# Low halves by GpSimd and DMA, high halves copied by VectorE, and a new order on each engine, in an iterated convolution on eight cores

## The diff under test

- All eight low halves are subtracted by GpSimd, and their shifted copies are made by DMA. VectorE copies the high halves alone, one group at a time.
- The inverse of the channel sum stays in PSUM, and the normalisation reads it there.
- Group 0 of strip A's ratios is shifted by DMA like the other three; ScalarE copies strip B's alone.
- TensorE's nine steps are parted into those on the high half and those on the low one, each with its own wait; all engines get a new order; semaphores are kept by strip; Ln and Exp can be issued apart.
- The strips are named by a constant CUT, which is 7, so their sizes stay. The buffers of the last stage (the MLP) are laid out anew, with the same transfers.

```diff
-            def shift_high(it, s):
-                dve.wait_ge(hi_ready, rank(it, s, 0) + 1)
-                shift(s, 0, slice(0, 1)).then_inc(hi_both, 1)
-
-            def low_part(it, s, g):
-                high, low = (h_even[:, g, part, h_slots(s), 2:2 + W] for part in range(2))
-                dve.wait_ge(hi_ready, rank(it, s, g) + 1)
-                dve.tensor_tensor(low, h_plane(s, g), high, ALU.subtract).then_inc(lo_ready[s], 1)
+            def shift_high(it, s, g):
                 a, e = H_CUT[s], H_CUT[s + 1]
+                dve.wait_ge(hi_ready[s], nth(it, g))
+                dve.tensor_copy(h_odd[64:128, g, 0, a:e, 2:2 + W], h_even[0:64, g, 0, a:e, 2:2 + W])
+                dve.tensor_copy(h_odd[0:64, g, 0, a + 1:e + 1, 2:2 + W], h_even[64:128, g, 0, a:e, 2:2 + W])\
+                    .then_inc(hi_both[s], 1)
...
             def channel_inverse(it, s):
-                inverse(norm_seed_rank(it, s), s, H_STRIP, EPS * H_SCALE)
+                total, seed_of_it = sum_bank(s, h_size(s)), norm_strip(norm, s, h_size(s))
+                dve.wait_ge(norm_seed_ready, norm_seed_rank(it, s) + 1)
+                step(dve.scalar_tensor_tensor(total, total, -EPS * H_SCALE, seed_of_it, ALU.add, ALU.mult))
+                step(dve.scalar_tensor_tensor(total, total, 2.0, seed_of_it, ALU.add, ALU.mult))
...
             for it in range(N_ITER):
                 if it > 0:
+                    shift_high(it - 1, A, 1)
+                    shift_high(it - 1, A, 2)
                     channel_inverse(it - 1, B)
                     normalise(it - 1, B, 0)
                     normalise(it - 1, B, 1)
-                    shift_high(it - 1, B)
-                    low_part(it - 1, B, 0)
+                    shift_high(it - 1, A, 3)
                     normalise(it - 1, B, 2)
-                    shift_rest(it - 1, B, 0)
-                    low_part(it - 1, B, 1)
-                    shift_rest(it - 1, B, 1)
                     normalise(it - 1, B, 3)
+                    shift_high(it - 1, B, 0)
                     newton(it, A, 0)
-                    shift_rest(it - 1, B, 2)
+                    shift_high(it - 1, B, 1)
+                    shift_high(it - 1, B, 2)
+                    newton(it, A, 1)
+                    shift_high(it - 1, B, 3)
                     ratio(it, A, 0)
-                    newton(it, A, 1)
-                    newton(it, B, 0)
-                    shift_rest(it - 1, B, 3)
...
+                newton(it, B, 0)
+                ratio(it, B, 0)
                 ratio(it, A, 1)
-                ratio(it, B, 0)
...
                 if it < LAST:
-
+                    product(it, B, 1)
                     normalise(it, A, 0)
-                    product(it, B, 1)
+                    product(it, B, 2)
                     normalise(it, A, 1)
-                    shift_high(it, A)
-                    low_part(it, A, 0)
-                    product(it, B, 2)
-                    shift_rest(it, A, 0)
                     normalise(it, A, 2)
-                    normalise(it, A, 3)
-                    low_part(it, A, 1)
+                    shift_high(it, A, 0)
                     product(it, B, 3)
                     channel_total(it, B)
-                    shift_rest(it, A, 1)
-                    low_part(it, A, 2)
-                    low_part(it, A, 3)
-                    shift_rest(it, A, 2)
-                    shift_rest(it, A, 3)
+                    normalise(it, A, 3)
```

The queue of SyncE and the order of GpSimd:

```diff
+            def shift_low(it, s, g):
+                a, e = H_CUT[s], H_CUT[s + 1]
+                sp.wait_ge(lo_ready[s], nth(it, g))
+                sp.dma_start(h_odd[64:128, g, 1, a:e, :], h_even[0:64, g, 1, a:e, :]).then_inc(lo_shifted[s][g], 16)
+                sp.dma_start(h_odd[0:64, g, 1, a + 1:e + 1, :], h_even[64:128, g, 1, a:e, :])\
+                    .then_inc(lo_shifted[s][g], 16)
...
             for it in range(N_ITER):
-                for g in range(1, GROUPS):
+                for g in range(GROUPS):
                     shift_ratio(it, g)
                 if it < 4:
                     load_residual(it)
+                if it < LAST:
+                    for s in range(STRIPS):
+                        for g in range(GROUPS):
+                            shift_low(it, s, g)
...
             def low_part(it, s, g):
-
                 high, low = (h_even[:, g, part, h_slots(s), 2:2 + W] for part in range(2))
-                pool.wait_ge(hi_ready, rank(it, s, g) + 1)
-                pool.tensor_tensor(low, h_plane(s, g), high, ALU.subtract).then_inc(pool_lo_ready, 1)
+                pool.wait_ge(hi_ready[s], nth(it, g))
+                pool.tensor_tensor(low, h_plane(s, g), high, ALU.subtract).then_inc(lo_ready[s], 1)
...
+                xseed_step(it, A, 0)
+                xseed_step(it, A, 1)
...
+                xseed_step(it, B, 0)
+                xseed_step(it, A, 2)
+                xseed_step(it, B, 1)
+                xseed_step(it, A, 3)
+                xseed_step(it, B, 2)
+                xseed_step(it, B, 3)
+                partial_sum(it, A, 1)
+                partial_sum(it, A, 2)
+                partial_sum(it, B, 1)
+                if it < LAST:
+                    low_part(it, A, 0)
+                partial_sum(it, B, 2)
+                if it < LAST:
+                    for g in range(1, GROUPS):
+                        low_part(it, A, g)
+                    for g in range(GROUPS):
+                        low_part(it, B, g)
```

TensorE and ScalarE:

```diff
+            def transposed_high(it, s, g):
+                if it > 0:
+                    pe.wait_ge(hi_both[s], nth(it - 1, g))
+                transposed_steps(it, s, g, range(0, HIGH_STEPS))
+
+            def transposed_low(it, s, g):
+                if it > 0:
+                    pe.wait_ge(lo_shifted[s][g], it * SHIFT_DMA)
+                transposed_steps(it, s, g, range(HIGH_STEPS, len(TRANSPOSED_STEPS))).then_inc(recon_done[s], 1)
...
-                    for g in range(GROUPS):
-                        transposed_conv(it, A, g)
-                        if g == 0:
-                            channel_sum(it - 1, B)
-                    for g in range(GROUPS):
-                        transposed_conv(it, B, g)
+                    transposed_high(it, A, 0)
+                    channel_sum(it - 1, B)
+                    transposed_low(it, A, 0)
+                    transposed_high(it, A, 1)
+                    transposed_high(it, A, 2)
+                    transposed_low(it, A, 1)
+                    transposed_low(it, A, 2)
+                    transposed_high(it, A, 3)
+                    transposed_low(it, A, 3)
+                    transposed_high(it, B, 0)
+                    transposed_low(it, B, 0)
+                    transposed_high(it, B, 1)
+                    transposed_low(it, B, 1)
+                    transposed_high(it, B, 2)
+                    transposed_high(it, B, 3)
+                    transposed_low(it, B, 2)
+                    transposed_low(it, B, 3)
...
             for it in range(N_ITER):
                 if it > 0:
-                    sum_seed(it - 1, B)
                     recon_seed(it, A, 0)
                     high_part(it - 1, B, 0)
                     high_part(it - 1, B, 1)
-                    recon_seed(it, A, 1)
+                    recon_log(it, A, 1)
                     high_part(it - 1, B, 2)
-                    recon_seed(it, A, 2)
                     high_part(it - 1, B, 3)
+                    recon_exp(it, A, 1)
+                    recon_log(it, A, 2)
+                    recon_log(it, A, 3)
+                    recon_exp(it, A, 2)
+                    recon_exp(it, A, 3)
...
                 sum_seed(it, A)
                 if it < LAST:
                     for g in range(GROUPS):
                         high_part(it, A, g)
+                    sum_seed(it, B)
```

More of the change, by code:

```diff
@@ L27 @@
 PLANES = STRIPS * GROUPS
[L29 to L32, removed]
+CUT = 7
+H_CUT = (0, CUT, SLOTS)
+R_CUT = (0, CUT, R_SLOTS)
+H_MOST = max(CUT, SLOTS - CUT)
+R_MOST = max(CUT, R_SLOTS - CUT)
 SEEDS = 4
@@ L80, in sem, with strip_sems, plane_sems @@
             return ctx.enter_context(nc.semaphore(name))
+        def strip_sems(name):
+            return [sem(f"{name}_a"), sem(f"{name}_b")]
+        def plane_sems(name):
+            return [[sem(f"{name}_{s}{g}") for g in range(GROUPS)] for s in "ab"]
         xn = sb("xn", [128, GROUPS, R_SLOTS, W])
@@ L90, in build_nnmf_block @@
         r_odd = sb("r_odd", [128, GROUPS, SLOTS, WP])
-        seed = sb("seed", [128, STRIPS, SEEDS, R_STRIP, W])
-        xseed = sb("xseed", [128, STRIPS, SEEDS, R_STRIP, W])
+        seed = sb("seed", [128, STRIPS, SEEDS, R_MOST, W])
+        xseed = sb("xseed", [128, STRIPS, SEEDS, R_MOST, W])
         usum = sb("usum", [128, SLOTS, W])
@@ L134, in deviation_bank, with mlp_size, mlp_tile @@
             return bank(GROUPS * s + GROUPS - 2, slots)
+        def mlp_size(t):
```

(136 more changed lines are left out.)

126 lines of the change are left out of this document (52 added, 74 removed).

## What the kernel has to compute

```python
# x: (8, 96, 56, 56); GROUPS = 4, N_ITER = 25, PAD = 1
def nnmf_conv2d(x, weight):
    w = jnp.abs(weight)
    w = w / (w.sum(axis=(1, 2, 3), keepdims=True) + EPS)
    x = x / (x.sum(axis=1, keepdims=True) + EPS)
    h0 = jnp.full((N, O, H, W), 1.0 / O, dtype=x.dtype)
    def body(i, h):
        recon = conv_transpose2d(h, w, padding, groups)
        ratio = x / (recon + EPS)
        h = h * conv2d(ratio, w, padding, groups)
        h = h / (h.sum(axis=1, keepdims=True) + EPS)
        return h
    return lax.fori_loop(0, 25, body, h0)

x = x + nnmf_conv2d(relu(layernorm_cf(x, ln1_w, ln1_b)), w_nnmf)
xl = transpose(x, (0, 2, 3, 1))
h = gelu(layernorm_last(xl, ln2_w, ln2_b) @ w1 + b1) @ w2 + b2
out = transpose(xl + h, (0, 3, 1, 2))
```

## The kernel as it stood

| what | value |
|---|---|
| measured time, median of 3 | 1139.09 us (1138.93 to 1141.06) |
| span of the profiled execution | 1137.0 us |
| VectorE busy | 921.7 us, 81% |
| TensorE busy | 936.7 us, 82% |
| ScalarE busy | 555.5 us, 49% |
| GpSimd busy | 389.9 us, 34% |
| chain that ended last | VectorE 58%, TensorE 20%, ScalarE 13%, issue 8%, DMA 1% |
| same Exp of strip B's inverse in two iterations on end | 501.03 us and 542.41 us |
| first three convolutions of the ratios begin | 519.03, 521.53, 523.94 us |
| transfer of a shifted ratio, issue to landing | 2.1 us (median) |
| mean granted clock of TensorE | 0.932 to 0.952 over the cores |

### Its profile

How to read it: one execution, slowest core, us unless ns; L and a number is a source line. 1 busy time by engine, 2 the same in 40 slices (tenths; PEclk the granted TensorE clock), 3 DMA queues, 4 the chain that set the end, 5 groups by cost and what they waited for, 6 DMA issues and landing times.

```text
span 1137.0 us, 16831 instructions; the slowest of 8 cores (1132.1 to 1137.5 us)
## 1 busy us (share of the span) xinstructions
PE 936.7 (82%) x6276; PEld 434.9 (38%) x6276; DVE 921.7 (81%) x1725; ACT 555.5 (49%) x1039; POOL 389.9 (34%) x382
## 2 busy tenths in 40 slices
PE   1797888887888788789789888888888988887977
PEld 0443333333334344344344344344334433343333
DVE  9679779878877977977987887797797798789651
ACT  2555446346445445544634644554554463464452
POOL 7133333234324324324323433432433442343200
PEclk8899998999999999999999989989989989989989
DMA  4010011000000000000000000000000000000142
GB/s 56 1 32 15 19 32 27 7 22 21 1 22 21 1 21 22 11 10 22 22 1 21 22 1 22 21 8 15 21 14 8 22 21 1 22 21 1 49 137 76
DMA packets 32978, 25.18 MB, mean 22 GB/s; under 512 B 19472, under 2 KB 32800, under 8 KB 32896
## 3 DMA queue, kind: packets, MB, share of 16 engines
q1 hardware_dynamic: 27008, 22.50, 8.2%
q10 hardware_dynamic: 5504, 1.20, 0.5%
q0 software_dynamic: 384, 0.40, 0.3%
HBM read 5.20 MB, written 4.42 MB: 8 GB/s over the span
## 4 chain that ended last, share of the span: by engine, by line
DVE 58%; PE 20%; ACT 13%; issue 8%; DMA 1%; POOL 0%; DVEq 0%; ACTq 0%
PE ps L435 14%; DVE h_odd L836 11%; DVE h_odd L835 11%; DVE h_even L848 8%; DVE h L829 8%; DVE h L817 4%; PE ps L400 4%; ACT r_odd L614 4%; ACT seed L548 3%; DVE norm L762 3%; DVE r_even L812 2%; DVE ps L761 2%; ACT r_odd L613 2%; DVE ps L805 2%; ACT seed L551 1%
## 5 line engine op out<-in xcount | busy, mean ns | idle before, releaser
L418 PE MATMUL ps<-h_odd,wt_t 128*64 128x392 f16 (+1 forms) x1800 | 409.1, 381 | 82.5 <-DVE h_odd L836 82.0
L435 PE MATMUL ps<-r_even,wt_c 128*64 128x392 f32 x1200 | 415.3, 495 | 22.1 <-ACT r_odd L614 22.1
L435 PE MATMUL ps<-r_odd,wt_c 128*64 128x392 f32 x1200 | 416.7, 496 | 0.0
L418 PE MATMUL ps<-h_even,wt_t 128*64 128x392 f16 (+1 forms) x1800 | 409.1, 381 | 0.0
L361 POOL TENSOR_TENSOR xseed<-xn,seed 128x392 f32<-128x392 f32 x200 | 217.3, 1093 | 381.3 <-ACT seed L551 371.3
L418 PEld LDWEIGHTS ps<-h_odd,wt_t 128*64 128x64 f16 x1800 | 203.4, 119 | 288.1 <-DVE h_odd L836 148.6
L435 PEld LDWEIGHTS ps<-r_even,wt_c 128*64 128x64 f32 x1200 | 153.2, 135 | 255.7 <-issue 232.7
L625 ACT ACTIVATE h_even<-h 128x392 f16<-128x392 f32 x192 | 99.3, 531 | 269.8 <-DVE h L829 269.8
L418 PEld LDWEIGHTS ps<-h_even,wt_t 128*64 128x64 f16 x1800 | 203.5, 120 | 1.0
L817 DVE TENSOR_TENSOR h<-h,ps 128x392 f32<-128x392 f32 x200 | 111.4, 558 | 109.0 <-PE ps L435 108.9
L435 PEld LDWEIGHTS ps<-r_odd,wt_c 128*64 128x64 f32 x1200 | 153.2, 135 | 0.0
(11 more groups left out here) (77 smaller groups left out, 586.5 us busy)
## 6 DMA issues: line engine op xcount, KB each, us to landing
r_odd<-r_even SPq DMA_DIRECT2D x75, 101.5 KB, 2.1
r_odd<-r_even SPq DMA_DIRECT2D x75, 87.0 KB, 2.1
y_scratch<-h SPq DMA_DIRECT2D x2, 784.0 KB, 8.6
n_scratch<-xn SPq DMA_DIRECT2D x2, 784.0 KB, 5.4
x_res<-in_x_dram SPq DMA_DIRECT2D x16, 73.5 KB
m_n<-n_scratch SPq DMA_DIRECT2D x8, 147.0 KB
m_y<-y_scratch SPq DMA_DIRECT2D x8, 147.0 KB
out_dram<-m_out ACTq DMA_DIRECT2D x8, 147.0 KB, 3.0
```

The costliest lines, as they stand in the source:

```text
L418: last = pe.matmul(dst[tile:tile + 64], wt_t[:, w_part, g, kx, :, :] .rearrange("p a b -> p (a b)"), src[:, g, h_part, a:e, col:col + W], ...
L435: last = pe.matmul(dst[tile:tile + 64], wt_c[:, g, kx, :, :].rearrange("p a b -> p (a b)"), src[:, g, a:e, kx:kx + W], start=kx == 0, stop ...
```

## Measured

New time over old: 0.913, so faster.

| | before | after |
|---|---|---|
| measured time, median | 1140.07 us (4 runs) | 1040.49 us (4 runs, 1037.62 to 1049.86) |
| span of the profiled execution | 1137.0 us | 1038.4 us |
| VectorE busy | 921.7 us | 807.6 us |
| GpSimd busy | 389.9 us | 501.9 us |
| mean granted clock of TensorE | 0.932 to 0.952 | 0.985 to 0.988 |

The ratio after to before is 0.913 (95% interval 0.909 to 0.918): 99.6 us less.

The account below looks back on a forecast made before the run. The prediction took VectorE to be the limit from the end of one normalisation to the first convolution of the ratios. Three terms summed to 3.2 us an iteration, 24 times 77 us, giving 1062 us, range 1020 to 1098.

Parts of the forecast that it names:

- the sum: Over an iteration, (a), (b) and (c) together save 3.2 us, 24 times 77 us.
- VectorE is the limit: From the end of one normalisation to the ratios' first convolution VectorE has almost no idle time and other engines wait.
- The price of a copy: VectorE's sixteen remaining copies an iteration: 0.6 to 0.8 us each, 10 to 13 us, so 2 to 5 us saved.
- (a): Between strip B's last products: two subtractions and two copies no longer stand there, about 1.3 us an iteration.
- (b): Strip B's inverse starts 1.24 us after its seed is there, behind copies; 0.8 us of that counted as saved.
- (c): Strip B's inverse to first convolution: two subtractions and a Newton step go, 2.0 us, against 0.9 us waiting copies: 1.1 us.
- The ratios' pace: In the convolutions of the ratios, about 2.4 us a group, claimed to stay.
- The low halves' way by GpSimd and DMA: About 1 us on GpSimd and 2.1 us of transfer, claimed hidden behind TensorE's high steps and VectorE's queue.
- The strongest rival: Every copy waits out one GpSimd operation, 16.6 us against 14.6, extra 2 us on the path: 1187 us; slower 0.07.

## Afterwards

### Why the prediction was right, and where its sum missed

The prediction was 1062 us (1020 to 1098) with 0.90 on faster; measured 1040.49 us against 1140.07 us. Direction and kind of cause were right; the gain was 99.6 us where the sum said 77 us, and one cause was not in the sum.

**The main cause.** Low work (the subtractions and shifted copies of the low halves) left VectorE in the stretch where its order holds up everything. With the order of before kept, leaving out VectorE's six subtractions and all copies of low halves made the kernel take 1035.57 us, as much as the whole change. Its VectorE was busy for 806.9 us, that of the change for 807.6 us, against 921.7 us before. Giving the low copies back to VectorE after the change cost 181.8 us. Giving back the six subtractions cost 44.7 us, though VectorE's busy time rose by 7.6 us only: most of that cost is waiting.

**VectorE is the limit: right.** The prediction read this from VectorE's nearly unbroken row between a normalisation and the first convolution of the ratios. With the six subtractions left out of the kernel before, 51.4 us less of VectorE's busy time gave 52.4 us; with the low copies left out too, 114.8 us less gave 103.8 us.

**The price of a copy: near.** It was put at 0.6 to 0.8 us, with a saving of 2 to 5 us of VectorE an iteration. It is 0.59 us and the saving 5.2 us, just over the upper end. More than half of it is waiting: a copy that waits for nothing takes 0.27 us, and with GpSimd's subtractions left out after the change a copy takes 0.37 us and the kernel 969.82 us. So GpSimd's subtractions, which the kernel needs, take back 70.7 us of what the change could have given.

**The terms of the sum**, per iteration: (a) the last products of strip B, that is from the Exp of strip A's inverse (ScalarE's seed of the inverse channel sum) to that of strip B's: 1.3 us said, 2.20 measured; (b) the inverse of strip B that no longer waits behind copies: 0.8 said, 1.17 measured; (c) from that inverse to the first convolution of the ratios: 1.1 said, 1.18 measured; from the first convolution to strip A's Exp: unchanged said, 0.44 us worse measured. 3.2 us against 4.11 us. The last stretch and (a) share strip A's Exp as their bound and are best taken together: from the first convolution to strip B's Exp 23.39 us became 21.63 us, 1.76 us less where the sum had 1.3. The steps that were mis-sized are so (a), by about 0.5 us net, and (b), by 0.4 us: the inverse now starts 0.07 us behind its seed, so nearly the whole wait of 1.24 us is gone and not 0.8 us of it. The prediction's 41.4 us for an iteration is that of the longer ones; the mean was 40.99 us.

**Why (a) gave more.** The prediction counted two subtractions and two copies that no longer stand between strip B's last products. From the end of strip A's inverse to the addition that completes strip B's total over the groups, VectorE's order took 7.32 us before and 5.23 us after (means of 23 iterations). Four copies of 2.48 us in all became two of 1.24 us, and two subtractions of 1.04 us went. Beside these, the change moved the last of strip A's four normalisations behind that addition, which the prediction did not count: normalisations and products together fell from 3.51 to 3.10 us. VectorE's idle time, most of it for TensorE's products, rose from 0.29 to 0.89 us.

**The ratios' pace: right, but the sum over channels starts later.** The first four convolutions of the ratios begin 2.50, 2.41 and 2.00 us apart before and 2.31, 2.33 and 2.13 us apart after. The 0.44 us are lost behind them. TensorE summed strip A over the channels between the steps of strip B's first convolution before, and does it behind the whole of that convolution after:

```diff
-                    conv(it, B, g, between=(lambda: channel_sum(it, A)) if g == 0 else None)
...
+                conv(it, B, 0)
+                channel_sum(it, A)
```

The addition that this sum waits for (VectorE's, L823 and L885) and the sum (TensorE's), first before and then after:

```profile
528.82 0.57 DVE L823 TENSOR_TENSOR usum<-usum,h 128x392 f32<-128x392 f32 x1
...
529.44 0.93 PE L400 MATMUL ps<-usum,negones 128*128 128x392 f32 x2
```

```profile
520.07 0.57 DVE L885 TENSOR_TENSOR usum<-usum,h 128x392 f32<-128x392 f32 x1
...
521.26 0.93 PE L435 MATMUL ps<-usum,negones 128*128 128x392 f32 x2
```

In the mean the sum begins 0.05 us behind the end of the addition before and 0.62 us behind it after. All five kernels with the new order show 0.62 us, all three with the old one 0.05 us.

**A new wait before the first convolution** lies inside (c). Group 0 of strip A's ratios comes by DMA and no longer from ScalarE; TensorE's idle time before the first convolution rose from 0.33 to 0.81 us in the mean. The page after has it in this line:

```profile
L476 PE MATMUL ps<-r_even,wt_c 128*64 128x392 f32 x1200 | 416.8, 496 | 31.9 <-DMA r_odd<-r_even 25.7
```

That this copy's new way is the cause is argued from the trace: it was not given back to ScalarE alone. Nor were TensorE's parted wait or the new order undone alone; that the old order reaches 1035.57 us with less work on GpSimd shows only that the gain can be had without them.

**What the prediction left out: the inverse in PSUM.** The prediction gave it no term. Put back in SBUF after the change, it cost 70.3 us: 1110.75 us. Stretch (a) then takes 11.53 us against 9.18 us, and against 11.38 us before, so with all subtractions on GpSimd the gain of (a) hangs on it. With the inverse in SBUF a normalisation has all operands there, and a pair that met GpSimd's work took 2.27 us; with it in PSUM, 1.03 us. In the kernel before, the inverse in SBUF had cost the normalisations nothing: all 200 took 557 to 569 ns. It is the change's own load on GpSimd, in the stretch in which they run, that would have made it dear. Without this part, the change would have gained about 30 us of its 99.6 us.

The Trainium skill (SBUF — State Buffer, section "Who interferes with whom") says that a VectorE instruction with two inputs in SBUF contends with a GpSimd instruction that reads SBUF, and that one with at most one such input and outside the two-port modes does not. The same section of the Trainium skill says that a copy can enter those modes, and that of two that contend the second to issue waits until the first is done. The trace agrees: 2.27 us against 1.03 us for the pair, and 0.87 us against 0.27 us for a copy of 64 x 392 float16.

**The low halves' way by GpSimd and DMA is hidden: right after the change, not in general.** The prediction took this way to be hidden behind TensorE's steps on the high halves. In the transposed convolutions after the change TensorE waits for VectorE's high copies (73.9 us over the span), and for low copies by DMA 0.6 us. With six subtractions on VectorE behind its high copies, TensorE waited 114.7 us for those transfers, and the kernel took 1085.20 us though VectorE was busy for only 7.6 us more.

**The strongest rival** had every copy wait out one operation of GpSimd, 16.6 us an iteration and 1187 us. The sixteen copies took 9.4 us. A group is copied by two instructions, one for each half of the partitions; more than half of the first ones did not wait, as their median of 272 ns shows beside 268 ns for the shortest, while three quarters of the second ones took over 600 ns.

### What to carry to other kernels

Before work is moved from VectorE to GpSimd, list every VectorE instruction that will run beside it and where its operands lie: here float16 copies within SBUF and normalisations with all operands in SBUF waited, those with one in PSUM did not. One operand kept in PSUM was worth 70.3 us of 99.6 us. Count what the move takes back by such waits, not only what it takes off: six subtractions of 94.8 us, put back on VectorE, raised its busy time by only 7.6 us. And look at where each sum or step of TensorE stands in its order: one that moved behind a whole convolution began 0.57 us later in each iteration, which no busy time shows.

### What the runs showed of the hardware that was not expected

- In the kernel with the inverse put back in SBUF, a normalisation (128 x 392, float32) with all operands in SBUF took up to 1375 ns beside GpSimd's work and 552 ns alone; GpSimd's own first sums took 1140 ns in the mean against 1018 ns with the inverse in PSUM, so both lose. In the kernel before, only GpSimd lost: its first sums took 1140 ns in the mean, the normalisations never more than 569 ns.
- Whether a copy waits can turn on which engine starts first by a fraction of a microsecond, and it repeats: iterations of the kernel before took 40.5 us or, 12 of 23, 41.4 us and a little more, and nearly all of the difference lies between the inverse and the first convolution. In the long one the copy begins 0.20 us behind GpSimd's product and waits; in the short one 41 us later it begins 0.01 us ahead of it, and the product takes the longer time:

```profile
515.30 1.17 POOL L361 TENSOR_TENSOR xseed<-xn,seed 128x448 f32<-128x448 f32 x1
515.50 1.20 DVE L836 COPY h_odd<-h_even 64x784 f16<-64x784 f16 x1
...
556.86 0.36 DVE L836 COPY h_odd<-h_even 64x784 f16<-64x784 f16 x1
556.87 1.35 POOL L361 TENSOR_TENSOR xseed<-xn,seed 128x448 f32<-128x448 f32 x1 [0.24 <-ACT seed L551]
```

- The mean granted clock of TensorE rose from 0.94 to 0.99 with the change. In the kernel before it was 1.00 (its level of 2.4 GHz) in the stretches from 499 to 505 us and from 519 to 541 us, and 0.79 in the mean (partly at 1.2 GHz) from 512 to 519 us, behind waits of TensorE of 1.64 and 1.26 us for h_odd; after, it was 1.00 in all stretches from 493 to 530 us. It was not the main cause of the gain. Two iterations of the kernel before, with their first convolutions at 109.09 and 150.44 us, had 1.00 and 0.89 between the inverse and the first convolution, and both took 16.22 us there. From strip B's Exp to its inverse 1.77 us passed at 1.00 as at 0.50. From the first convolution on the clock was 1.00 or nearly so before and after.
